# Attention in two 64-row array halves, two score tiles, turns by DMA

### What does this kernel compute?

```python
# x: (16, 2048, 1024); 16 heads of 64
x = x + attn_a(layernorm(x))   # rope on q and k, softmax over all 2048 keys, times v, times Wo
x = x + ffn(layernorm(x))      # one of 8 experts per sequence: gelu(h @ W1) @ W2, then @ Wo
x = x + attn_b(layernorm(x))   # causal linear attention in buckets of 64
x = x + ffn(layernorm(x))
# attn_a, the stage that the change touches:
scores = softmax(einsum('bhqd,bhkd->bhqk', q, k) / sqrt(1024))
out = einsum('bhqk,bhkd->bhqd', scores, v)
return out.transpose(0, 2, 1, 3).reshape(B, S, D) @ Wo.T
```

### What does the change do?

Every matmul between the first and the last score of the attention contracts 64 rows, but for four small router units. A value matmul of 128 rows becomes two of 64 rows on the two halves of the array; the two accumulators of a tile's query blocks lie in two banks, one half of the array works for one, the other half for the other, and then they swap (parts 0 and 1 of `pe_values`, with a semaphore `pvh` between them). The units go in pairs, each in its own bank, in 16 steps of two 64-row matmuls, swapping halves after step 8 (`pe_pair`). The second accumulator bank comes from the third score tile, so that two are left. The order on TensorE goes by single tiles in place of pairs of tiles. The turns `tr`, `x` and `f` are no longer units: the SyncE queue turns them by DMA. The fetch of the second feed-forward weights (`gather_w2`) moves from the last attention iteration to the units after it, and 26 `o` units stand after the attention instead of 18; one `v` unit moves ahead of the first score.

```diff
-    o_ps = half[6][:, 0:264].rearrange("p (b e) -> p b e", b=4)
+    o_ps = wide[2][:, :, 0:132].rearrange("p b (h e) -> p b h e", h=2)
+    rows64 = [slice(64 * i, 64 * i + 64) for i in range(2)]
...
+    PLAN, routed, placed = {}, [0], [0]
+
+    def put_pair(n, first, second, *sizes):
+        lo = 0
+        for size in sizes:
+            assert n not in PLAN and lo // 8 == (lo + size - 1) // 8
+            PLAN[n] = first, second, lo, lo + size
+            n, lo = n + 1, lo + size
+        assert lo == 16
+
+    def put_router(n):
+        assert n not in PLAN
+        PLAN[n] = ("r", routed[0]), None, 0, 16
+        routed[0] += 1
+
+    def out():
+        placed[0] += 1
+        return "o", 0, placed[0] - 1
+
     def plan(it):
 
-        at, j = {}, it + 1
-
...
+        n0, even, dense = it * NTL, (2,) * 8, (2, 2, 2, 2, 3, 3, 2)
+
+        def put(starts, names, sizes):
+            for n, name in zip(starts, names.split()):
+                pair = [out() if a == "o" else (a, it + 1, int(g_)) for a, g_ in (name[:2], name[2:])]
+                put_pair(n0 + n, *pair, *sizes)
+
+        three = "k0v0 q0k1 v1q1 k2v2 q2k3 v3q3"
         if it == 0:
-            for g_ in (2, 3):
-                put_unit(g_ - 2, ("v", 0, g_), 8)
-            for g_, w in ((1, 2), (2, 3), (3, 16)):
-                put_unit(w, ("q", 0, g_), 8)
-            project((4, 10, 18), (4, 4), (4, 4), (4, 4))
-            for a, w, sizes in (("k", 24, (3, 3, 2)), ("v", 27, (4, 4)), ("q", 29, (3, 3, 2))):
-                put_unit(w, (a, j, 3), *sizes)
-        elif it < 6 or it == 14:
-            for g_, w, long in ((0, 2, "kq"), (1, 10, "v" if it < 14 else ""), (2, 18, "kq"), (3, 26, "")):
-                for a in "kvq":
-                    w = put_unit(w, (a, j, g_), *((3, 3, 2) if a in long else (4, 4)))
+            put_pair(0, ("v", 0, 3), ("q", 0, 1), 4, 4, 4, 4)
+            put_pair(5, ("q", 0, 2), ("q", 0, 3), *even)
+            put(range(15, 56, 8), three, dense)
         elif it < 8:
-            layout = ("kvqxkxvqxx", "kxvxqxkvxq") if it == 6 else ("xkvxqxkxvxq", "xkxvqxkvq")
-            first, tt = 0 if it == 7 else 2, 8 * (it - 6)
-            for part, letters in enumerate(layout):
-                w = (first, 18)[part]
-                n = dict(k=2 * part, v=2 * part, q=2 * part)
-                for a in letters:
-                    if w == 1:
-                        w = 2
-                    if a == "x":
-                        w, tt = put_unit(w, ("x", tt), 8), tt + 1
-                    else:
-                        sizes = (8,) if a == "v" and (part, n[a]) != (0, 0) else (4, 4)
-                        w, n[a] = put_unit(w, (a, j, n[a]), *sizes), n[a] + 1
-        elif it < 14:
-            project((2, 9, 18), (4, 4), (4, 4), (4, 4))
-            for a, w in zip("kvq", (25, 27, 29) if it < 11 else (25, 28, 30)):
-                put_unit(w, (a, j, 3), *((4, 4) if w > 25 or it < 11 else (3, 3, 2)))
+            put((1, 11, 21, 30, 41, 51), three, even)
+        elif it in (9, 10):
+            put(range(4, 53, 8) if it == 9 else (4, 15, 26, 34, 42, 50, 58), "k0v0 q0o0 k1v1 q1o0 k2v2 q2k3 v3q3", dense)
+            for n in (61, 66) if it == 9 else (13, 24):
+                put_router(n0 + n)
+        elif it < 15:
+            put(range(4, 61, 8), "k0v0 q0o0 k1v1 q1o0 k2v2 q2o0 k3v3 q3o0", dense)
         else:
-            for u, w in ((29, 1), (30, 5), (31, 9)):
-                put_unit(w, ("o", 0, u), 3, 3, 2)
-            for k, w in ((2, 4), (3, 8), (0, 14), (1, 16)):
-                put_unit(w, ("f", k), 8)
-            for u in range(14):
-                put_unit(18 + u, ("o", 1, u), 8)
-        for w in (0, 8, 15, 16, 24, 31):
-            if (it, w) in SPARE:
-                put_unit(w, SPARE[it, w], 8)
-        return at
-
-    ROUTER_AT = {(9, 24): 0, (9, 31): 1, (10, 15): 2, (10, 24): 3}
-    spare = [(8, w) for w in (8, 15, 16, 24, 31)]
-    spare += [(it, w) for it in range(9, 14) for w in (0, 8, 15, 16, 24, 31)
-              if (it, w) != (10, 16) and (it < 11 or w < 31)]
-    spare += [(14, 0), (14, 16)]
-    SPARE, u = {}, 0
-    for at in spare:
-        if at in ROUTER_AT:
-            SPARE[at] = "r", ROUTER_AT[at]
-        else:
-            SPARE[at], u = ("o", 0, u), u + 1
-    assert u == 29
-
-    PLAN = [plan(it) for it in range(NIT)]
-
-    TAIL = [[("tr", 15, 1)], [("o", 1, 14)], [("o", 1, 15)], [("o", 1, 16), ("o", 1, 17)], [("o", 1, 18)],
-            [("o", 1, 19)], [("o", 1, 20), ("o", 1, 21)], [("o", 1, 22)], [("o", 1, 23)], [("o", 1, 24)],
-            [("o", 1, 25), ("o", 1, 26)], [("o", 1, 27)], [("o", 1, 28)], [("o", 1, 29)], [("o", 1, 30)],
-            [("o", 1, 31)]]
-    FIRST = [("k", 0, 0), ("v", 0, 0), ("q", 0, 0), ("k", 0, 1), ("v", 0, 1), ("k", 0, 2), ("k", 0, 3)]
-    UNITS = FIRST + [PLAN[it][w][0] for it in range(NIT) for w in range(32) if w in PLAN[it] and PLAN[it][w][2] == 8
-                     ] + [u for us in TAIL for u in us]
+            for i in range(4):
+                put_pair(n0 + 4 + 8 * i, out(), out(), *dense)
+            for i in range(3):
+                put_pair(n0 + (42, 50, 57)[i], ("o", 1, 2 * i), ("o", 1, 2 * i + 1), *dense)
+
...
+    TAIL = [[("o", 1, u) for u in us] for us in
+            ((6, 7), (8, 9), (10, 11), (12,), (13, 14), (15, 16), (17,), (18, 19), (20, 21), (22,),
+             (23, 24), (25, 26), (27,), (28, 29), (30,), (31,))]
...
+        g.wait_ge(sm["rope"], V("rope", ("q", 15, NG - 1)))
+        for c in range(NFC):
+            g.wait_ge(sm["fmm"], V("fmm", ("o", 1, 6 + c)))
+            gather_w2(g, 1, 0, range(c, c + 1))
...
+    def turn(sy, dst, src, sem, key):
+        sy.dma_start_transpose(dst, src).then_inc(sm[sem], N(sem, key, 16))
+
...
+    def sp_turn_o(sy, it, part):
+
+        if it == 14:
+            sy.wait_ge(sm["fmm"], V("fmm", ("o", 0, (17, 31)[part])))
+        sy.wait_ge(sm["nrm"], V("nrm", (it, 4 * part + 3)))
+        turn(sy, oT[it // NP][it % NP][:, part * 1024:(part + 1) * 1024].rearrange("p (c t) -> p c t", c=NCH),
+             on[part][:].rearrange("p c d -> p (c d)"), f"ot{part}", it)
+
+    def sp_turn_first(sy, k):
+
+        sy.wait_ge(sm["lnv"], V("lnv", (1, k)))
+        turn(sy, F_[1].xnT[0][:, :, k * 128:(k + 1) * 128], a_xn[0][:], f"ft{k}", (1, k))
+
...
+    def pe_step(t, unit, b, r, c, first, last):
+
+        kind = unit[0]
+        if kind in "kq":
+            j, g_ = unit[1:]
+            return t.matmul(half[b], w_h[j % 2][r, "kq".index(kind), c, :], xT[g_][r, c, :], start=first, stop=last)
+        if kind == "o":
+            s, u = unit[1:]
+            tt, hf = o_tile(s, u), u % 2
+            return t.matmul(half[b], oT[s][c][r, tt * 128:(tt + 1) * 128], w_o[r, c, hf * 512:(hf + 1) * 512],
+                            start=first, stop=last)
+        j, g_ = unit[1:]
+        tl = c // 2
+        for cc in range(c % 2 * 4, c % 2 * 4 + 4):
+            ins = t.matmul(half[b][:, tl * 128:(tl + 1) * 128], xT[g_][r, cc, tl * 128:(tl + 1) * 128],
+                           w_h[j % 2][r, 2, cc, :], start=(first and cc == 0), stop=(last and cc == 7),
+                           skip_group_check=True)
+        return ins
+
...
+    def pe_pair(t, first, second, lo, hi):
+
+        if lo == 0:
+            pe_free(t, first)
+            pe_ready(t, first)
+            pe_ready(t, second)
+        sides = ((first, 6, 0), (second, 7, 1))
+        if first[0] == "v":
+            sides = sides[::-1]
+        if lo == 8:
+            t.wait_ge(sm["fmh"], V("fmh", first))
+        for step in range(lo, hi):
+            for unit, b, side in sides:
+                ins = pe_step(t, unit, b, rows64[side ^ step // 8], step % 8, step == 0, step == 15)
+                if step == 15:
+                    ins.then_inc(sm["fmm"], N("fmm", unit))
+            if step == 7:
+                ins.then_inc(sm["fmh"], N("fmh", first))
 
     def pe_scores(t, i):
 
         it, G, m = i // NTL, i // 8 % 8, i % 8
-        if i >= 3:
-            t.wait_ge(sm["ex"], V("ex", i - 3))
+        if i >= 2:
+            t.wait_ge(sm["ex"], V("ex", i - 2))
         elif i == 0:
             t.wait_ge(sm["fev"], V("fev", FIRST[-1]))
         if G == 0 and m % 2 == 0:
@@ -1047,33 +1071,36 @@
             roped(t, ("q", it, G // 2))
         for kl in range(2):
             kc = 2 * m + kl
-            for hh in range(2):
-                r = slice(hh * 64, hh * 64 + 64)
-                ins = t.matmul(wide[i % 3][:, hh, kl * 256:(kl + 1) * 256],
-                               k_h[it % 2][r, kc * 128:(kc + 1) * 128],
+            for hh, r in enumerate(rows64):
+                ins = t.matmul(wide[i % 2][:, hh, kl * 256:(kl + 1) * 256], k_h[it % 2][r, kc * 128:(kc + 1) * 128],
                                q_h[it % 2][r, G * 256:(G + 1) * 256], start=True, stop=True)
         ins.then_inc(sm["st"], N("st", i))
 
-    def pe_values(t, i):
+    def pe_values(t, i, part):
 
```

(207 more changed lines are left out.)

74 lines of the change are left out of this document (21 added, 53 removed).

### What did one profiled run look like?

The page is one execution under the profiler, slowest core; times in us unless marked ns, Lnnn a source line. Parts: engine busy times, 40 slices in busy tenths (PEclk is TensorE's granted clock), DMA queues, the critical chain, the costliest instruction groups (busy, mean ns, idle before and its releaser), DMA issues.

```text
span 2833.3 us, 67642 instructions; the slowest of 8 cores (2817.8 to 2833.3 us)
## 1 busy us (share of the span) xinstructions
PE 2745.1 (97%) x25186; PEld 1479.6 (52%) x25186; DVE 978.1 (35%) x1824; ACT 1594.1 (56%) x1864; POOL 1021.8 (36%) x1121
## 2 busy tenths in 40 slices
PE   4999999999999999999999998999999999999999
PEld 3666666666666665444444444445445444444444
DVE  6222225522222223232222214666666622222221
ACT  5999999988988897132332323444444432222222
POOL 5544445544434453032252212333334432232221
PEclk9999999999999999999999999999999999999999
DMA  5141123122122238554566216233325472554220
GB/s 155 34 71 30 45 62 88 45 82 65 43 73 73 73 78 199 170 125 101 124 126 130 75 57 149 75 98 108 90 75 119 87 171 75 127 117 114 75 77 36
DMA packets 203386, 263.25 MB, mean 93 GB/s; under 512 B 119040, under 2 KB 139584, under 8 KB 203072
## 3 DMA queue, kind: packets, MB, share of 16 engines
q1 hardware_dynamic: 174544, 197.78, 23.9%
q0 software_dynamic: 28528, 61.14, 13.8%
HBM read 211.92 MB, written 67.11 MB: 98 GB/s over the span
## 4 chain that ended last, share of the span: by engine, by line
PE 93%; ACT 2%; issue 2%; DVE 1%; DMA 0%; POOL 0%; SPq 0%; ACTq 0%; another core or an unknown queue 0%; DVEq 0%; POOLq 0%
PE wide L1177 16%; PE wide L1155 16%; PE bank L1072 11%; PE wide L1052 10%; PE wide L1196 8%; PE bank L1018 7%; PE wide L1211 7%; PE bank L1307 4%; PE bank L1022 4%; PE bank L1029 4%; PE bank L1211 4%; ACT af L1807 1%; ACT e_sb L1725 1%; PE bank L1025 1%; PE wide L1242 1%
## 5 line engine op out<-in xcount | busy, mean ns | idle before, releaser
L1725 ACT ACTIVATE e_sb<-wide 128x1024 bf16<-128x1024 f32 x1024 | 972.0, 1036 | 101.9 <-PE wide L1052 79.7
L1155 PE MATMUL wide<-f_xnT,w1s 128*128 128x512 bf16 x2048 | 447.6, 379 | 0.0
L1177 PE MATMUL wide<-h_sb,w2s 128*128 128x512 bf16 x2048 | 445.8, 379 | 0.0
L1733 ACT ACTIVATE h_sb<-wide,b1f 128x512 bf16<-128x512 f32 x256 | 175.7, 687 | 469.2 <-PE wide L1155 468.2
L1072 PE MATMUL bank<-v_h,e_sb 128*128 128x65 bf16 x8192 | 348.4, 194 | 8.3 <-issue 5.0
L1072 PEld LDWEIGHTS bank<-v_h,e_sb 128*128 128x128 bf16 x8192 | 286.2, 98 | 118.6 <-issue 118.0
L1052 PE MATMUL wide<-q_h,k_h 64*128 64x256 bf16 x4096 | 320.4, 273 | 9.4 <-ACT e_sb L1725 7.2
L1155 PEld LDWEIGHTS wide<-f_xnT,w1s 128*128 128x128 bf16 x2048 | 200.1, 98 | 240.6 <-issue 0.5
L1177 PEld LDWEIGHTS wide<-h_sb,w2s 128*128 128x128 bf16 x2048 | 200.4, 98 | 239.9
L1575 DVE SCALAR_TENSOR_TENSOR f_xt<-wide,f_xt 128x512 f32<-128x512 f32 x128 | 88.6, 692 | 561.8 <-PE wide L1196 484.7
L553 POOL TENSOR_TENSOR rt<-rsw,sin_t 128x512 bf16<-128x512 bf16 x126 | 145.3, 1153 | 344.5 <-DMA rsw<-raw 344.5
(11 more groups left out here) (249 smaller groups left out, 3090.9 us busy)
## 6 DMA issues: line engine op xcount, KB each, us to landing
f_xt<-xs SPq DMA_DIRECT2D x64, 512.0 KB, 4.3
x_res<-xin SPq DMA_DIRECT2D x44, 512.0 KB
rsw<-raw SPq DMA_DIRECT2D x512, 32.0 KB, 1.9
xs<-x_res SPq DMA_DIRECT2D x32, 512.0 KB, 3.4
xs<-f_xt SPq DMA_DIRECT2D x32, 512.0 KB, 4.8
b_xt<-xs SPq DMA_DIRECT2D x32, 512.0 KB
xs<-b_xt SPq DMA_DIRECT2D x32, 512.0 KB, 2.9
yout<-f_xt SPq DMA_DIRECT2D x32, 512.0 KB, 5.1
```

What stands on the lines that cost most here:

```text
L1155: ins = t.matmul(half[fc % 2], f.w1[s][:, c, fc * 128:(fc + 1) * 128], f.xnT[G % 2][:, c, :], start=(c == 0), stop=(c == NCH - 1))
L1177: ins = t.matmul(half[2 + jc % 2], f.w2[s][fc // 8][:, fc % 8, jc * 128:(jc + 1) * 128], f.h[:, fc, :], start=(fc == 0), stop=(fc == NFC - 1))
L1725: a.activation(e_sb[i % NE][:], wide[i % 3][:].rearrange("p a b -> p (a b)"), AF.Exp, scale=INV_SCALE_A).then_inc(sm["ex"], N("ex", i))
L1733: a.activation(F_[n].h[:, fc, :], half[fc % 2], AF.Gelu, bias=b1f[:, s, fc:fc + 1]).then_inc(sm["hev"], N("hev", (n, G, fc)))
```

### How long did it take before?

| | |
|---|---|
| time, median of 3 runs | 2841.8 us (2835.68 to 2994.87) |
| profiled execution, its own time | 2834.83 us |
| span of its slowest core | 2833.3 us (8 cores: 2817.8 to 2833.3) |
| TensorE matmul busy | 2745.1 us (97%) |
| ScalarE busy | 1594.1 us (56%) |
| VectorE busy | 978.1 us (35%) |
| GpSimd busy | 1021.8 us (36%) |
| granted TensorE clock, slowest core | 0.994 |

### What happened to the run time?

The edit cost 5.6% of the run time.

The kernel became slower: 2997.74 us (median of 4 runs, 2996.01 to 3000.08) against 2839.91 us; the ratio is 1.0559 with a 95% interval of 1.0523 to 1.0595. The profiled execution spans 2994.5 us on its slowest core.

A forecast was written before the change was run, and what follows sets the result against it. The prediction took ScalarE and TensorE as nearly balanced in the attention, with 971 us of exponentials unchanged. Its terms, -60 + 14.5 + 2, gave about -43 us and so 2800 us, range 2766 to 2862.

The forecast's parts named there:

- ScalarE is idle for 98.3 us, about 78 can be won, and I expect 60: In the softmax attention, ScalarE's idle time, mostly waiting for scores, shrinks by 60 us of at most about 78.
- About 20 us of that idle time lie before the first exponential, so at most 78 can be won: Of ScalarE's 98.3 us idle, about 20 precede the first exponential, capping the gain at about 78 us with exponentials unchanged.
- strongest rival: Attention's 64-row value matmuls follow one another, 0.52 us a tile, not 0.26; about 2,940 us; chance of slower overall 0.14.
- Changes between half and whole array cost 0.2 us a round, and the change removes them: On TensorE in the attention, some 0.2 us of each 1.80 us round of two tiles goes to these changes and is saved.
- If two 64-row value matmuls run side by side, TensorE falls below ScalarE's pace: In the attention, full overlap of the halves puts TensorE below ScalarE's pace nearly everywhere; 60 of 78 us expected.
- Eight more units after the attention, 14.5 us: After the attention, where only TensorE counts, eight more units at 3.62 us for two add about 14.5 us.
- 2 us for the v unit ahead of the first score: Before the attention's first score, the v unit placed there adds 2 us.
- The DMA turns and the later weight fetch stay hidden: The DMA turns and the later weight fetch should stay hidden; no time was added for them.

### Why was the prediction wrong?

The prediction was 2800 us, range 2766 to 2862; the kernel took 2997.74 us, 5.6% more than before. The main cause is TensorE's instruction stream. Halving the rows of each matmul took the attention from 16,006 to 26,939 matmuls, each with its weight load. TensorE's instructions arrive in packets by DMA, and intervals of over 0.5 us between two of its instructions that ended just after such a packet had landed (late fetches) added up to 93.5 us in place of 6.1. It ran at 1.2 instead of 2.4 GHz for 76.8 us in place of 18.8. With 2,928 of the matmuls merged into wider ones of the same columns, and nothing else changed, the time fell by 48 us and the late fetches to 60.0 us; at most 10 of the 48 us came from stretches without a late fetch. With whole rows again for values and units, late fetches fell to 1.9 us and the time to 2950.86 us; it did not fall further because changes between half and whole array then came twice a tile: groups of eight tiles without a late fetch or the lower clock took 9.02 us instead of 8.56.

- **"ScalarE is idle for 98.3 us, about 78 can be won, and I expect 60": this step failed.** The sum held only durations of matmuls and no term for how fast instructions arrive. ScalarE's idle time did not fall; over the whole span it rose from 101.9 us to 226.2 us. On core 0 the attention became 146.5 us longer: about 101 us in groups of eight tiles touched by late fetches or the lower clock, about 46 us because the other groups (untouched below) take 8.56 us and not 8.20.
- **"About 20 us of that idle time lie before the first exponential, so at most 78 can be won": a misreading.** The first exponential starts at 58.2 us, ahead of the stretch from 60 us on in which the 98.3 us were counted, so all of them lie in the attention. The attention took 1,069 us before, and not the 1,049 that the sum of the strongest rival starts from. This misreading did not cause the miss.
- **"Changes between half and whole array cost 0.2 us a round, and the change removes them": right.** Eight scores went from 0.54 to 0.43 us, four slices of a unit from 0.96 to 0.86. With whole rows put back in the new order, where the layout changes twice a tile, untouched groups took 9.02 us.
- **"If two 64-row value matmuls run side by side, TensorE falls below ScalarE's pace": the condition held, the conclusion did not.** Sixteen halves take 0.275 us in the median, where eight whole ones took 0.26. The strongest rival, halves one after the other and 2,940 us, did not happen; the kernel was slower than that rival's time for another reason. (That sum also took 109 pairs of units where the plan has 111, some 7 us.)
- **No term for the wait between groups of tiles.** The next eight tiles' values wait until VectorE has read the accumulators, and with two score tiles and single-tile order the next scores stand behind them. TensorE's interval just before that first value matmul grew from 0.20 to about 0.50 us in the median. With one VectorE operation left out, untouched groups fell to 8.31 us, but the kernel's time only from 2997.74 to 2987.17 us, and late fetches grew to 104.7 us. What keeps 8.31 above ScalarE's 7.6 was not tried.
- **"Eight more units after the attention, 14.5 us": right.** The part after the last exponential grew by 12.4 us.
- **"2 us for the v unit ahead of the first score": too much, and harmless.** The first exponential starts at 58.4 us, 58.2 before.
- **"The DMA turns and the later weight fetch stay hidden": right as far as tried.** Making all 52 new turns plain copies left the kernel at 3005.24 us; the transfers as such were not taken away. The later weight fetch was not undone alone; no more was lost after the attention than the eight units cost.

How much of the 101 us is standing still and how much the lower clock, no run separates, since none removed one without the other. An estimate from the traces of core 0 can be made: idle time behind late fetches grew by some 68 us, and 65 us more at half the clock are worth at most 32 us. Also open is why the kernel before, with 9,500 matmuls added by cutting the units and so nearly as many instructions as the changed kernel, lost only 66 us, with late fetches of 35.4 us. One difference that the timelines show and no run isolates is how densely instructions come at the peak: sixteen value matmuls in 0.275 us in the changed kernel, 32 small ones of a unit in 1.03 us in that one. The order by single tiles and the two score tiles were not undone alone either; with whole rows they went with late fetches of 1.9 us, so they do not make fetches late by themselves. The count of instructions is a cause that was shown; it isn't the whole of what makes a fetch late. Dense DMA is part: loading only an eighth of most projection weights, with no instruction of TensorE changed, saved 33 us and took late fetches from 93.5 to 73.0 us.

### What carries over to other kernels?

Count TensorE's instructions per microsecond before cutting matmuls into smaller ones, even where the pieces run side by side: busy time does not show the fetch, but the count of instruction packets, the time between two of them and "issue" in the chain do. Where TensorE stops in the middle of a run that has no wait in it, look for an instruction packet that landed shortly before it went on. And when a second small wait is taken away while fetches are late, don't count on its full price: here 0.25 us less in each group of eight tiles, 32 us in all, gave 10.6 us, and late fetches grew by 11.

### What did the runs show of the hardware?

- TensorE resumed about 1.4 us after a late 16,384-byte instruction packet had ended (medians of the eight cores 1.37 to 1.45 us); the packet itself took about 1.0 us. 72.0 of the 81.7 us that TensorE of the changed kernel sat idle in stretches of over 0.5 us ended 1.1 to 1.7 us after such a packet.
- The median time between instruction packets in the attention was 7.6 us before, 8.4 with whole rows in the new order, 5.5 with wide v units and 5.1 after the change; late fetches were 6.1, 1.9, 60.0 and 93.5 us. The kernel before with cut units had 5.2 us and 35.4 us, so the interval alone doesn't settle it.
- The same four score matmuls took 0.22 us with 64-row matmuls around them and 0.32 us with whole-array matmuls around them.
- Two 64-row matmuls of 65 columns on the two halves, accumulating in two banks, together took 0.034 us, one whole matmul of 65 columns 0.032 us.
